# Four graph layers on one core: two extra waits of the gather engine on the edge products of the attention layer

### Which function is being tuned?

```python
Q_h, K_h, V_h = x @ Wq + bq, x @ Wk + bk, x @ Wv + bv     # per node, 8 heads of 12
E = edge_attr @ We + be                                  # per edge
score = (K_h[src] * Q_h[dst] / sqrt(12) * E).sum(-1)     # per edge and head
score = exp(clip(score, -5, 5))
wV = segment_sum(V_h[src] * score, dst)
Z  = segment_sum(score, dst)
x  = layernorm(x + wV / (Z + 1e-6))
```

### What does the change do?

In the loop over groups `n`, from the fifth group on, POOL waits in front of the first gather until `e_done` has reached `n + 3`, that is until the edge products of group `n - 1` are made. In front of the fourth of the five gathers it waits until `e_done` has reached `n + 4`, that is until those of group `n` itself are made. Nothing else is changed. `wait_alone` is a wait with a semaphore increment behind it.

```diff
+    PACED_FROM = 4
...
                 for n in range(C * CG):
                     wait_alone(pool, A.used, n + (USED0 + 1 - KV_RING))
+                    if n >= PACED_FROM:
+                        wait_alone(pool, A.e_done, n + EA_RING)
                     for j in range(G):
+                        if j == 3 and n >= PACED_FROM:
+                            wait_alone(pool, A.e_done, n + EA_RING + 1)
                         col = n * G + j
                         pool.indirect_dma_start(
```

### What did one profiled run look like?

The page is one execution under the profiler, slowest core; times in us unless marked ns, Lnnn a source line. Parts: engine busy times, 40 slices in busy tenths (PEclk is TensorE's granted clock), DMA queues, the critical chain, the costliest instruction groups (busy, mean ns, idle before and its releaser), DMA issues.

```text
span 1746.9 us, 26682 instructions
## 1 busy us (share of the span) xinstructions
PE 1112.9 (64%) x6454; PEld 834.8 (48%) x6454; DVE 1411.3 (81%) x3052; ACT 752.7 (43%) x1413; POOL 901.2 (52%) x824
## 2 busy tenths in 40 slices
PE   3788888836555555565565455555555766569987
PEld 2545555525444444454444344444434555447765
DVE  6789889838888888888887777777777887769998
ACT  5577777843222222222222333333333333248865
POOL 0000000027777777777777777777777877700000
PEclk9999999965555555555555555555555555579999
DMA  4000000036555555555555455544445555400000
GB/s 180 1 1 8 15 15 17 21 84 163 132 132 135 140 135 132 134 142 135 135 138 134 125 133 131 128 129 131 131 134 132 134 137 152 99 6 1 2 15 15
DMA packets 132223, 168.85 MB, mean 97 GB/s; under 512 B 61668, under 2 KB 102722, under 8 KB 131618
## 3 DMA queue, kind: packets, MB, share of 16 engines
q1 hardware_dynamic: 93250, 88.12, 18.6%
q0 software_dynamic: 38880, 79.68, 18.1%
HBM read 155.11 MB, written 12.58 MB: 96 GB/s over the span
## 4 chain that ended last, share of the span: by engine, by line
DVE 32%; POOL 23%; issue 17%; PE 11%; ACT 9%; DMA 4%; ACTq 2%; DVEq 1%; POOLq 0%; SPq 0%
POOL area L774 23%; ACT counts L817 4%; DMA area<-kv_tab,dst_all 4%; PE bank L1208 3%; DVE msg L2214 3%; DVE ya L2284 3%; DVE area L2221 3%; PE bank L1483 2%; DVE agg L2214 2%; DVE sc L2225 2%; DVE msg L2204 2%; ACT area L825 2%; DVE agg L2204 2%; DVE msg L2209 2%; ACTq L461 2%
## 5 line engine op out<-in xcount | busy, mean ns | idle before, releaser
L774 POOL DMA_INDIRECT area<-kv_tab,dst_all x810 | 897.6, 1108 | 622.1 <-issue 608.1
L1422 PEld LDWEIGHTS bank<-w_edge_t,ya 97*128 97x128 f32 x1620 | 361.3, 324 | 31.2 <-DMA ya<-ea_in 13.3
L1422 PE MATMUL bank<-w_edge_t,ya 97*128 97x96 f32 x1620 | 360.9, 408 | 12.7 <-DMA ya<-ea_in 12.7
L1439 PE MATMUL bank<-msg,oh_b 128*128 128x312 bf16 x405 | 119.6, 442 | 233.9 <-DVE msg L2214 233.9
L1940 DVE TENSOR_TENSOR area<-area,bank 128x480 f32<-128x480 f32 x162 | 105.7, 653 | 149.2 <-DMA area<-kv_tab,dst_all 84.4
L1439 PE MATMUL bank<-agg,oh_b 128*128 128x312 bf16 x405 | 117.9, 437 | 164.9 <-DVE agg L2214 164.9
L1056 ACT ACTIVATE agg<-sc 128x40 f32<-128x40 f32 x81 | 19.3, 238 | 403.3 <-DVE sc L2228 403.3
L1056 ACT ACTIVATE msg<-sc 128x40 f32<-128x40 f32 x81 | 19.4, 239 | 386.6 <-DVE sc L2228 386.6
L1439 PEld LDWEIGHTS bank<-msg,oh_b 128*128 128x128 bf16 x405 | 42.7, 121 | 280.2 <-DVE msg L2214 128.1
L1208 PE MATMUL bank<-area,agg 128*128 128x300 f16 x816 | 146.9, 311 | 29.9 <-ACT counts L817 19.3
L1633 DVE TENSOR_TENSOR area<-agg,key 128x1200 f16<-128x1200 f16 x204 | 149.8, 775 | 0.0
(11 more groups left out here) (241 smaller groups left out, 1936.4 us busy)
## 6 DMA issues: line engine op xcount, KB each, us to landing
ya<-ea_in SPq DMA_DIRECT2D x162, 240.0 KB
agg<-slot_row SPq DMA_DIRECT2D x162, 157.5 KB
area<-kv_tab,dst_all POOLq DMA_INDIRECT x810
q_land<-q_tab SPq DMA_DIRECT2D x486, 7.9 KB
sum<-agg SPq DMA_DIRECT2D x3, 1261.0 KB, 12.2
kv_tab<-msg SPq DMA_DIRECT2D x25, 96.0 KB, 1.6
q_tab<-msg SPq DMA_DIRECT2D x25, 72.0 KB, 1.6
flush<-sum SPq DMA_DIRECT2D x27, 52.0 KB
```

What stands on the lines that cost most here:

```text
L774: pool.indirect_dma_start(kv[:, n % KV_RING, j, :], None, kv_tab, bass.IndirectOffsetOnAxis(ap=dst_all[:, col:col + 1], axis=0)).then_inc( ...
L1422: last = nc.tensor.matmul(E_ps[u][:, j * D:(j + 1) * D], ea[0:D + 1, g % EA_RING, j * P:(j + 1) * P], w_edge_t[:, :], start=True, stop=True)
L1439: last = nc.tensor.matmul(acc[:, 0:3 * WT].rearrange("p (d k) -> p d k", k=3), oh_b[:, g % 2, j, :], halves_2[g % 2][:, j, :, 1:4], start= ...
```

### What were the times without the change?

| | |
|---|---|
| median of 3 runs | 1744.56 us (1737.52 to 1749.72) |
| profiled execution | 1748.62 us, span 1746.9 us |
| PE matmul busy | 1112.9 us (64%) |
| VectorE busy | 1411.3 us (81%) |
| ScalarE busy | 752.7 us (43%) |
| POOL busy | 901.2 us (52%) |
| PE clock granted, in the attention layer | 0.5 of full speed in most of it |

### What was predicted before the run?

The prediction took POOL's gathers to bound the attention layer. 70 us of stalls in 11 pair chunks, less 15 us for shorter gathers, gave +55 us, so 1800 us, with a range of 1752 to 1845 us.

### Did it help?

Run time went up by 8.9%.

The changed kernel takes 1892.24 us (median of 10 runs, 1887.28 to 1899.4) against 1737.28 us of the kernel before (10 runs): a ratio of 1.0887, with a 95% interval of 1.0855 to 1.0918, or 155 us more.

The account below looks back on a forecast made before the run.

Parts of the forecast that it names:

- one stall in each of 11 chunks: Pair chunks, group 4: POOL stands about 6.4 us before the fourth gather, eleven times that being 70 us.
- shorter gathers: Gathers that avoid meeting L2214 while POOL stands in a pair chunk, and a little elsewhere: 15 us taken off.
- POOL's gathers set the layer's pace: Attention layer: 810 gathers at 1.108 us plus 0.30 us between them fill 1140 us; POOL is never held up.
- elsewhere the waits cost little: Most groups: waits already satisfied when POOL comes, edge products being made about five microseconds before their gathered rows are used.
- 6.4 us for the stall at group 4: Chunk shown: last two gathers had begun by about 1180.3 us; now the fourth begins at 1186.64, POOL standing about 6.4 us.
- a phase that misses L2214 in all groups: Middle wait locks fourth and fifth gathers; two thirds of 130 us go, giving 1725 us; faster by over 1%: chance 0.15.
- the whole 130 us: All gathers: excess from those that begin with L2214 on VectorE, 810 x 0.16 = 130 us.

### Why the prediction failed, and what it had right

The prediction was 55 us of loss: 70 us for one stall in each of 11 chunks, less 15 us for shorter gathers. The trace has 205 us of stalls (96 us at the group that was forecast, 73 us at one that was not, 36 us elsewhere) less 58 us for shorter gathers, and POOL's first gather came 2 us earlier.

**The main cause.** The change made the kernel slower, 1892.24 us against 1737.28 us, because POOL bounds the attention layer and is now made to wait, in front of the fourth of five gathers, for edge products that PE makes late in the 11 chunks with a node pair. PE puts a pair's transposes in front of the edge products of group 3 and its matrix product in front of those of group 4 (a group is five gathers, a chunk six groups, numbered 0 to 5). Only these 22 waits, added to the kernel before, took it from 1743.1 to 1883.42 us. With all waits, but the pair's work moved behind the edge products in PE's order, the kernel took 1794.44 us; that order without the waits took 1733.13 us, 7 us less than the kernel before. TensorE's clock is not the cause: in nearly all of the layer 0.5 of full speed was granted in both kernels (1.2 GHz, the lower of its two levels), and one matmul of the edge products took 408 ns before and 411 after.

**Right: POOL's gathers set the layer's pace, and idle time of POOL lengthens the kernel, less what the gathers become shorter by.** In the kernel before no gap between two gathers was longer than 0.32 us. Turning PE's order round without waits took 4 us out of VectorE's step from group 3 to 4 in most pair chunks, and the kernel gained 7 us in all: VectorE was not what bound it. In the changed kernel the gathers' busy time fell by 58.2 us and their idle time rose by 202.5 us; the sum, 144.3 us, is the growth of the span, 144.1 us. That sum has to come out so where the kernel ends a fixed time behind the last gather, as it did in all kernels (220 to 223 us); it divides the loss and does not prove its cause.

**Right in the main: elsewhere the waits cost little.** Chunks 0 to 13, which have no pair, grew from 583.2 to 591.9 us. But 30 waits outside groups 3 and 4 of the pair chunks held POOL as well, 36 us in all, a term that the prediction put at nothing.

**Wrong: one stall in a pair chunk, at group 4.** The prediction took PE's wait in front of the pair's product and priced that alone. PE had a second one in front of the pair's transposes, 3.8 us for VectorE's normalisation of the rows (L2163), which made the edge products of group 3 late as well. From 560 to 1500 us of the kernel before:

```profile
PE bank L1400 <- DVE lo L2163: 37.9, 10, 3.8
```

It had cost VectorE nothing, since these products still ended 1.75 us before VectorE used them, with the rows long there, so no wait of VectorE pointed to it. In the changed kernel POOL stood 73 us there, summed over 11 chunks. Group 3 added about 40 us: the waits of both groups cost 140 us, those of group 4 alone took the kernel from 1740.57 to 1841.66 us, 101 us.

**Wrong in size: 6.4 us for the stall at group 4.** It came out of a bound: the fourth gather had begun *by* the time at which VectorE was free and waited for PE alone. How much earlier was left open, and the bound, 1180.3 us in the chunk that was read, was used as the value. There the fourth gather of group 4 had begun 11 us before that:

```profile
1169.14 0.94 POOL L774 DMA_INDIRECT area<-kv_tab,dst_all  x1 [0.30 <-issue]
```

In the kernel before, the last gather of that group had ended 4 to 22 us ahead of VectorE's use of it, by chunk. The end of the edge products was taken as fixed, too; but the pair's product in front of them waits for a ScalarE copy that stands behind the scores of group 3, so the waits moved it as well, and PE's wait for that copy grew from 44.2 to 82.8 us (ten chunks). The stall was 8.7 us on average in the changed kernel (95.7 us in 11 chunks) and 10.4 us when group 4 was the only one that waited (114.2 us). The term was 70 us; the two groups together were 169 us.

**Missed: the head start.** VectorE, not POOL, was slower inside the pair chunks 14 to 22 before, at 44.8 us for each, and POOL ran ahead; chunk 23, which has no pair, then took 28.2 us. With the waits it took 41.6 us, 13.4 us more. It is not a loss of its own to be added to POOL's account: it is the place at which a part of POOL's idle time comes due.

**Right in kind, too small: shorter gathers.** The prediction took off 15 us for gathers that no longer meet L2214 on VectorE (the low parts for the segment sum); all gathers together gave back 58.2 us. Its rival, a phase that misses L2214 in all groups, came half true: by the timeline, 52 gathers began within 0.1 us of the start of that operation before, and 25 after. It could not outweigh 202.5 us of idle time. Nor does L2214 hold the whole 130 us that the prediction put down to it: gathers that began from 0.1 us ahead of its start to 0.75 us behind it held 77 us of the excess before and 43 us after, 34 of the 58.2 us; what made the others shorter is not shown.

**What the trace of a gather does not hold.** VectorE used the rows of a group no earlier than 1.7 us after the end of the last gather's row in any of the kernels, and mostly 2 to 3 us after it. So a wait in the middle of a group put 0.8 us of release, two gathers and that landing between PE and VectorE: in one pair chunk VectorE started 5.4 us behind the edge products of group 3 and 5.8 us behind those of group 4, where it had started 0.04 us behind their end in the kernel before. The Trainium skill, "Perfetto Trace Analysis", section "DMA Instruction — SWDGE (GPSIMD)", says that the profile ends such a row when the last descriptor is written and not when the data has moved; the trace agrees, by these 1.7 us at least.

**Still open.** With all waits and PE's order turned round, 51 us of loss stay. POOL's idle time rose by 93 us there, and 64 us of it lie in the pair chunks, mostly at 2.2 to 2.3 us in front of the fourth gather of groups 3 and 4. By the starts of VectorE's scores, chunks 0 to 13 are 10 us longer than in the kernel before, 14 to 22 are 15 us longer, chunk 23, where the head start was spent, 14 us, and the last three 5 us. In one pair chunk PE's segment sum stands there in front of the edge products of both groups, and waits 5.52 and 2.73 us for L2219 on VectorE (L2214 of the kernel before):

```profile
1092.78 1.46 PE L1444 MATMUL bank<-msg,oh_b 128*128 128x312 bf16 x5 [5.52 <-DVE msg L2219]
...
1101.95 1.48 PE L1444 MATMUL bank<-agg,oh_b 128*128 128x312 bf16 x5 [2.73 <-DVE agg L2219]
```

That this is what keeps them late, and that it accounts for the 51 us, is not shown.

### What carries over to other kernels?

Before a wait is put into the engine that bounds a stage, look up at every place of the loop when the awaited work really ends, above all behind work that only some turns of the loop contain; late places hide where the engine that uses the work comes later still, and its waits in the old profile do not point to all of them. A time by which something *must have* happened is a bound on a stall, not its size. If an engine has no gaps between its instructions, a new wait costs its idle time less what its instructions become shorter by; but both have to be forecast, and here they were 70 against 205 us and 15 against 58 us.

### What did the runs show of the hardware?

A gather that started within 0.1 us of the start of L2214 on VectorE (two operands from SBUF, 1.30 us) took 1.88 us on average in the kernel before, one that started 0.6 us behind it 1.29 us, and one that started 0.4 us ahead of it 0.95 us, as without it. The later it starts, the less it loses, as if it had to wait for the end of that operation. The Trainium skill, "SBUF — State Buffer", section "Who interferes with whom", says that a VectorE instruction with two SBUF inputs contends with a GpSimd instruction that reads SBUF; the gathers read their indices there, and these numbers agree for L2214.

A wait of POOL that PE's products ended was over 0.79 to 0.80 us after the end of the last product in nearly all cases, against gaps of 0.30 us between gathers that wait for nothing. In 8 cases of the changed kernel it was 3.0 us: always at the 24th of 90 gathers, so once in three chunks (but not in the first 90), as here, where the last six matmuls of a group 4 ended at 535.09 us. The profile puts such a wait down to "issue", though it is one for the products:

```profile
533.60 1.49 PE L1427 MATMUL bank<-w_edge_t,ya 97*128 97x96 f32 x6
...
538.10 1.47 POOL L779 DMA_INDIRECT area<-kv_tab,dst_all  x1 [2.21 <-issue]
```

A kernel with only the 22 waits in groups 3 and 4 of the pair chunks had it at the same gathers, as far as these waits stand in front of them, so it does not hang on the number of waits or instructions before them. The same gathers had a gap of 0.30 us where no wait stood in front of them. The cause is open; it makes up 8 x 2.2 = 18 us of the 202.5.
